# Transposing k of five tiles by DMA, scaling tile 0 first, and new instruction orders

## The edit

The five steps `kT.0` to `kT.4` leave PE's list and `kTe.0` to `kTe.4` leave ScalarE's; `dk.0` to `dk.4` join SyncE's list and `kTv.0` to `kTv.4` join VectorE's. The transposing DMA of k now also waits until the staging use of its buffer is over. VectorE does the statistics and the scaling of tile 0 (`bn.0 agg.0 xn.0`) before it turns to tile 1, and ScalarE computes the scale of tile 0 (`lnx.0 rsx.0`) before the first sign pass (`sg.0`). All other lists are reordered, among them the order of loads on SyncE, the order of the weight pieces, and the order of the last steps of tile 15. The beginnings of the lists, and the one change of code:

```diff
 PE_ORDER = """
-xnT.0 f0_0.0 xnT.1 f0_1.0 xnT.2 f0_0.1 xnT.3 f0_1.1 f0_0.2 f0_1.2 f0_2.2 f0_2.1 f0_3.2 f0_0.3 f0_1.3 f0_2.0 f0_3.0
...
-k0.2 k1.1 v0.4 kT.0 k0.4 kT.2 sc.0 k1.3 v1.0 qT.2 qT.4 k0.1 k1.4 sc.2 v1.1 kT.1 v0.0 k0.3 sc.1 kT.4 xnT.5 v0.2 v1.2
-kT.3 av.0 q0.5 sc.3 k1.5 q1.5 p1.0 av.1 p0.0 f1.5 f0.5 av.2 k0.5 v0.5 sc.4 p1.1 p0.1 v1.4 v0.3 p1.2 sc.5 v1.5 p0.2
...
+xnT.0 f0_0.0 xnT.1 f0_0.1 xnT.2 xnT.3 f0_1.1 f0_1.0 f0_0.2 f0_1.2 f0_2.0 f0_2.1 f0_3.1 f1_0.1 f1_1.1 xnT.4 f0_3.0
...
+f0_2.3 f0_3.3 f1.4 f1_3.2 f0.4 q0.1 q0.0 q0.2 q0.3 q1.1 q1.2 q1.3 q1.0 q1.4 q0.4 k1.3 qT.3 qT.0 k1.2 k1.0 qT.4 qT.2
+v0.4 k0.0 qT.1 k0.1 k1.1 v1.0 k0.2 v0.1 k0.4 sc.0 k0.3 xnT.5 v0.0 v1.3 sc.2 q1.5 v1.1 av.0 k1.4 sc.1 k1.5 v0.2 p1.0
+p0.0 sc.3 f1.5 v1.2 av.1 q0.5 sc.4 v1.4 f0.5 v1.5 av.2 p1.1 p0.1 k0.5 v0.5 p1.2 v0.3 p0.2 av.4 q0.6 v0.6 f1.6 av.3
...
 ACT_ORDER = """
-sg.0 lnx.0 rsx.0 xnTe.0 lnx.1 lnx.2 rsx.1 rsx.2 sg.4 lnx.3 rsx.3 sg.1 lnx.4 rsx.4 xnTe.1 sg.5 xnTe.2 sg.2 xnTe.3 sg.3
...
+lnx.0 rsx.0 sg.0 xnTe.0 lnx.1 rsx.1 sg.4 sg.1 lnx.2 rsx.2 xnTe.1 sg.5 lnx.3 rsx.3 xnTe.2 sg.2 xnTe.3 sg.3 lnx.4 rsx.4
...
 DVE_ORDER = """
-bn.0 agg.0 bn.1 xn.0 bn.2 agg.1 agg.2 bn.3 xn.2 agg.3 bn.4 xn.1 agg.4 wr.0 xn.3 xn.4 wr.1 wr.4 wr.3 wr.6 wr.2 wr.13
...
+bn.0 agg.0 xn.0 bn.1 agg.1 bn.2 xn.1 agg.2 bn.3 xn.2 agg.3 xn.3 bn.4 agg.4 xn.4 wr.0 wr.2 wr.3 wr.5 wr.1 wr.14 wr.7
...
 SP_ORDER = """
-x.0 stf.0 x.1 x.2 stf.4 x.3 x.4 stf.1 stq.0 stf.5 stf.2 stf.3 stq.1 stq.4 stf.6 stq.3 stf.7 stq.6 stq.2 stq.13 stq.7
-stq.5 stq.11 stq.8 stq.14 x.5 stq.15 stq.12 stq.10 stq.9 c.1 dP.0 dv.1 dv.0 dP.1 dP.2 da.0 dv.2 dP.3 da.1 dq.5 y.0
...
+x.0 stf.0 x.1 stf.4 x.2 stf.1 x.3 stf.5 stf.2 x.4 stf.3 stf.6 stq.0 stq.2 stf.7 stq.3 stq.5 stq.1 stq.14 stq.7 stq.4
+stq.6 stq.15 stq.13 stq.9 stq.12 x.5 stq.8 stq.11 stq.10 c.1 dk.0 dk.1 dk.2 dP.0 dv.0 dk.3 dP.2 da.0 dv.1 dk.4 dP.1
+y.0 dP.3 da.1 dv.2 x.6 dq.5 dP.4 da.2 dv.4 y.1 dx.6 dk.5 dv.3 x.7 da.4 y.2 dv.5 da.3 x.8 dx.7 dP.5 dq.6 dk.6 dx.8 dk.7
...
@@ SyncE's list, the case of dq and dk @@
                     if t >= back:
                         sync.wait_ge(done_t, CT[('sc', t - back)])
+                    if h == 'k':
+                        wait_unstaged(sync, 'kT', t)
                     dst = qT_sb[t % R] if h == 'q' else kT_sb[t % RK]
                     sync.dma_start_transpose(out=dst[:, :].rearrange("p (c j) -> p c j", j=128),
```

More of the change, by code:

```diff
@@ L41 @@
 PE_ORDER = """
-xnT.0 f0_0.0 xnT.1 f0_1.0 xnT.2 f0_0.1 xnT.3 f0_1.1 f0_0.2 f0_1.2 f0_2.2 f0_2.1 f0_3.2 f0_0.3 f0_1.3 f0_2.0 f0_3.0
-f0_3.1 f0_2.3 f1_0.1 f0_3.3 f1_0.2 f1_1.2 f1_0.3 f1_1.3 f1_1.1 f1_2.1 xnT.4 f1_2.3 f1_0.0 f1_1.0 f1_3.1 f1_2.0 f1_2.2
-f1_3.2 f0.4 f1_3.3 f1_3.0 f1.4 q0.3 q0.0 q0.2 q0.1 q1.3 q1.0 q1.1 q1.2 qT.0 qT.3 q1.4 q0.4 k1.0 k1.2 qT.1 v0.1 k0.0
-k0.2 k1.1 v0.4 kT.0 k0.4 kT.2 sc.0 k1.3 v1.0 qT.2 qT.4 k0.1 k1.4 sc.2 v1.1 kT.1 v0.0 k0.3 sc.1 kT.4 xnT.5 v0.2 v1.2
-kT.3 av.0 q0.5 sc.3 k1.5 q1.5 p1.0 av.1 p0.0 f1.5 f0.5 av.2 k0.5 v0.5 sc.4 p1.1 p0.1 v1.4 v0.3 p1.2 sc.5 v1.5 p0.2
@@ L47 @@
[L47 to L51, removed]
@@ L52 @@
-q0.15 k1.15 v1.15 q1.15 sc.14 v1.14 v0.15 p0.12 f0.14 av.13 p1.11 av.14 p1.12 sc.15 f1.14 p0.13 p0.14 PT.15 p1.14
-av.15 p1.13 f1.15 aT.15 f0.15 p3.15 p0.15 p2.15
+xnT.0 f0_0.0 xnT.1 f0_0.1 xnT.2 xnT.3 f0_1.1 f0_1.0 f0_0.2 f0_1.2 f0_2.0 f0_2.1 f0_3.1 f1_0.1 f1_1.1 xnT.4 f0_3.0
+f1_2.1 f0_2.2 f0_3.2 f1_0.0 f1_0.3 f0_0.3 f0_1.3 f1_3.1 f1_1.0 f1_2.0 f1_3.0 f1_0.2 f1_1.2 f1_2.2 f1_1.3 f1_2.3 f1_3.3
+f0_2.3 f0_3.3 f1.4 f1_3.2 f0.4 q0.1 q0.0 q0.2 q0.3 q1.1 q1.2 q1.3 q1.0 q1.4 q0.4 k1.3 qT.3 qT.0 k1.2 k1.0 qT.4 qT.2
@@ new lines @@
+v0.4 k0.0 qT.1 k0.1 k1.1 v1.0 k0.2 v0.1 k0.4 sc.0 k0.3 xnT.5 v0.0 v1.3 sc.2 q1.5 v1.1 av.0 k1.4 sc.1 k1.5 v0.2 p1.0
+p0.0 sc.3 f1.5 v1.2 av.1 q0.5 sc.4 v1.4 f0.5 v1.5 av.2 p1.1 p0.1 k0.5 v0.5 p1.2 v0.3 p0.2 av.4 q0.6 v0.6 f1.6 av.3
+f0.6 p1.4 sc.5 q1.6 k1.6 p0.3 k0.6 k0.7 v0.7 k1.7 v1.7 f0.7 av.5 p0.4 f1.7 sc.6 v1.6 p1.3 q1.7 q0.7 v0.8 av.6 q0.8
+p1.5 p0.5 k1.8 sc.7 p0.6 q1.8 k0.8 v1.8 av.7 f1.8 f0.8 p1.6 k0.9 q0.9 q1.9 sc.8 k1.9 v0.9 f0.9 v1.9 p1.7 p0.7 av.8
+f1.9 q0.10 q1.10 sc.9 k0.10 k1.10 p0.8 p1.8 v0.10 v1.10 av.9 f0.10 f1.10 q0.11 q1.11 sc.10 k0.11 k1.11 p0.9 p1.9 v0.11
@@ L54 @@
+av.10 v1.11 f0.11 f1.11 q0.12 q1.12 sc.11 k0.12 k1.12 p0.10 p1.10 v0.12 v1.12 av.11 f0.12 f1.12 q0.13 q1.13 sc.12
+k0.13 k1.13 v0.13 f0.13 k0.14 f1.13 v0.14 p1.11 av.12 k1.14 q0.14 q1.14 k0.15 p1.12 k1.15 sc.13 q1.15 v1.14 v1.13
+sc.14 q0.15 v0.15 v1.15 av.13 p0.11 av.14 p0.12 f1.15 sc.15 f1.14 p0.13 p1.13 PT.15 p0.14 av.15 f0.14 p1.14 aT.15
+f0.15 p2.15 p0.15 p3.15
 """
 ACT_ORDER = """
-sg.0 lnx.0 rsx.0 xnTe.0 lnx.1 lnx.2 rsx.1 rsx.2 sg.4 lnx.3 rsx.3 sg.1 lnx.4 rsx.4 xnTe.1 sg.5 xnTe.2 sg.2 xnTe.3 sg.3
@@ L59 @@
[L59 to L73, removed]
@@ L74 @@
-sk1.14 lk0.14 ek0.14 vE0.13 lk1.14 ek1.14 si1.13 sq1.14 lnx.15 lq1.14 rsx.15 eq1.14 vE0.14 ex0.13 si0.13 sq0.14 ex1.13
-lq0.14 eq0.14 sk0.15 lk0.15 sq0.15 ek0.15 lq0.15 sk1.15 eq0.15 vE1.15 lk1.15 ek1.15 sq1.15 ex0.14 vE1.14 ex1.14 lq1.15
-eq1.15 vE0.15 si0.14 ex0.15 ex1.15 si1.14 PTe.15 si1.15 aTe.15 si0.15
+lnx.0 rsx.0 sg.0 xnTe.0 lnx.1 rsx.1 sg.4 sg.1 lnx.2 rsx.2 xnTe.1 sg.5 lnx.3 rsx.3 xnTe.2 sg.2 xnTe.3 sg.3 lnx.4 rsx.4
+sg.6 si0.1 si0.0 xnTe.4 si0.2 sg.7 si1.1 si1.0 si1.3 si0.3 si1.4 si1.2 si0.4 sq0.1 lq0.1 sq0.0 eq0.1 sq0.2 lq0.0 eq0.0
@@ new lines @@
+sq0.3 lq0.2 eq0.2 lq0.3 sq1.1 eq0.3 lq1.1 sq1.2 eq1.1 lq1.2 eq1.2 sq1.3 lq1.3 sq1.0 eq1.3 lq1.0 sq1.4 eq1.0 sq0.4
+lq1.4 eq1.4 lq0.4 sk1.3 eq0.4 lk1.3 sk1.2 ek1.3 sk1.0 lk1.2 ek1.2 lk1.0 vE0.4 ek1.0 sk0.0 lk0.0 ek0.0 sk0.1 sk1.1
+lk0.1 lnx.5 ek0.1 lk1.1 vE1.0 ek1.1 rsx.5 sk0.2 lk0.2 vE0.1 ek0.2 sk0.4 ex1.0 ex0.0 lk0.4 sk0.3 ek0.4 lk0.3 vE0.0
+xnTe.5 ek0.3 vE1.3 ex0.2 sq1.5 ex1.2 vE1.1 lq1.5 eq1.5 sk1.4 lk1.4 ek1.4 ex1.1 ex0.1 sk1.5 vE0.2 lk1.5 ek1.5 ex1.3
+ex0.3 si1.5 vE1.2 sq0.5 ex0.4 ex1.4 lq0.5 vE1.4 eq0.5 si0.5 vE1.5 lnx.6 sk0.5 rsx.6 vE0.5 lk0.5 ek0.5 vE0.3 sq0.6
@@ new lines @@
+vE0.6 lq0.6 eq0.6 si1.6 si0.6 lnx.7 rsx.7 ex1.5 sq1.6 ex0.5 lq1.6 sk1.6 eq1.6 lk1.6 ek1.6 sk0.6 sk0.7 lk0.6 lnx.8
+ek0.6 rsx.8 lk0.7 vE0.7 ek0.7 sk1.7 lk1.7 vE1.7 ek1.7 si0.7 si1.7 ex0.6 ex1.6 vE1.6 sq1.7 lq1.7 sq0.7 eq1.7 lq0.7
+vE0.8 eq0.7 sq0.8 lq0.8 eq0.8 sk1.8 ex1.7 ex0.7 lk1.8 ek1.8 sq1.8 sk0.8 lq1.8 lnx.9 eq1.8 rsx.9 lk0.8 vE1.8 ek0.8
+si1.8 si0.8 lnx.10 rsx.10 sk0.9 sq0.9 lk0.9 ek0.9 lq0.9 sq1.9 eq0.9 ex0.8 lq1.9 sk1.9 eq1.9 ex1.8 lk1.9 vE0.9 ek1.9
+si0.9 vE1.9 si1.9 lnx.11 sq0.10 rsx.11 sq1.10 lq0.10 eq0.10 lq1.10 eq1.10 sk0.10 ex0.9 sk1.10 lk0.10 ex1.9 ek0.10
@@ new lines @@
+lk1.10 ek1.10 vE0.10 vE1.10 si0.10 si1.10 lnx.12 sq0.11 rsx.12 sq1.11 lq0.11 eq0.11 ex0.10 lq1.11 eq1.11 sk0.11 ex1.10
+sk1.11 lk0.11 ek0.11 lk1.11 ek1.11 vE0.11 vE1.11 si0.11 si1.11 lnx.13 sq0.12 rsx.13 sq1.12 lq0.12 eq0.12 ex0.11 lq1.12
+eq1.12 sk0.12 ex1.11 sk1.12 lk0.12 ek0.12 lk1.12 ek1.12 vE0.12 vE1.12 si0.12 si1.12 lnx.14 sq0.13 rsx.14 sq1.13 lq0.13
+eq0.13 lq1.13 sk0.13 eq1.13 ex0.12 ex1.12 sk1.13 lk0.13 ek0.13 vE0.13 lk1.13 ek1.13 si0.13 sk0.14 si1.13 lk0.14 lnx.15
+ek0.14 rsx.15 vE0.14 sk1.14 sq0.14 lk1.14 ek1.14 lq0.14 sq1.14 eq0.14 lq1.14 sk0.15 eq1.14 lk0.15 ek0.15 sk1.15 ex0.13
@@ L77 @@
+ex1.13 lk1.15 sq1.15 ek1.15 vE1.14 lq1.15 eq1.15 vE1.13 ex1.14 ex0.14 sq0.15 vE0.15 lq0.15 eq0.15 vE1.15 si1.15 ex0.15
+ex1.15 si1.14 PTe.15 si0.14 aTe.15 si0.15
 """
 DVE_ORDER = """
-bn.0 agg.0 bn.1 xn.0 bn.2 agg.1 agg.2 bn.3 xn.2 agg.3 bn.4 xn.1 agg.4 wr.0 xn.3 xn.4 wr.1 wr.4 wr.3 wr.6 wr.2 wr.13
-wr.7 wr.5 wr.11 rq0.3 wr.8 rq0.0 wr.14 mq0.3 mq0.0 rq0.2 rq0.1 wr.15 mq0.2 rq1.3 mq0.1 rq1.0 wr.12 rq1.1 mq1.0 mq1.3
-rq1.2 mq1.1 qTe.3 wr.10 mq1.2 rq1.4 wr.9 rq0.4 qTe.0 mq1.4 rk1.0 mq0.4 qTe.1 rk1.2 mk1.0 mk1.2 bn.5 rk0.0 agg.5 rk0.2
@@ L84 @@
[L84 to L98, removed]
@@ L99 @@
-kTv.15 sb0.12 rcp.14 aE0.13 aE1.13 qTe.15 aE1.14 aE0.14 sb1.11 sb1.12 mx0.15 mx1.15 sm0.15 sm1.15 sb0.13 rcp.15 sb0.14
-sb1.14 aE0.15 aE1.15 sb1.13 bg1.15 bx1.15 pg3.15 bg0.15 ga3.15 bx0.15 pg0.15 ga0.15 pg2.15 ga2.15
+bn.0 agg.0 xn.0 bn.1 agg.1 bn.2 xn.1 agg.2 bn.3 xn.2 agg.3 xn.3 bn.4 agg.4 xn.4 wr.0 wr.2 wr.3 wr.5 wr.1 wr.14 wr.7
+wr.4 wr.6 rq0.1 wr.15 wr.13 rq0.0 mq0.1 rq0.2 mq0.0 rq0.3 wr.12 rq1.1 mq0.3 mq0.2 rq1.2 mq1.1 wr.9 mq1.2 rq1.3 wr.11
+rq1.0 mq1.3 wr.10 rq1.4 mq1.0 rq0.4 mq1.4 wr.8 mq0.4 rk1.3 qTe.3 qTe.0 rk1.2 mk1.3 qTe.4 rk1.0 mk1.2 qTe.2 mk1.0 rk0.0
@@ new lines @@
+qTe.1 bn.5 mk0.0 rk0.1 agg.5 rk1.1 mk0.1 mk1.1 xn.5 rk0.2 kTv.0 mk0.2 mx1.0 mx0.0 rk0.4 sm1.0 sm0.0 rk0.3 kTv.2 mk0.4
+rcp.0 kTv.1 mk0.3 mx0.2 mx1.2 sm0.2 rq1.5 sm1.2 aE0.0 aE1.0 mq1.5 kTv.3 rk1.4 mx1.1 mx0.1 mk1.4 sm1.1 sm0.1 rcp.2
+rcp.1 rk1.5 sb1.0 mk1.5 kTv.4 sb0.0 mx1.3 mx0.3 sm1.3 sm0.3 rcp.3 aE1.1 aE0.1 mx0.4 mx1.4 rq0.5 sm0.4 sm1.4 mq0.5
+rcp.4 aE0.2 aE1.2 sb1.1 bn.6 sb0.1 agg.6 rk0.5 xn.6 mk0.5 sb1.2 sb0.2 aE0.4 aE1.4 kTv.5 qTe.5 rq0.6 mq0.6 bn.7 aE1.3
+agg.7 aE0.3 sb1.4 mx1.5 xn.7 mx0.5 sm1.5 rq1.6 sm0.5 rcp.5 rk1.6 mq1.6 sb0.3 mk1.6 bn.8 rk0.6 agg.8 rk0.7 qTe.6 mk0.6
@@ new lines @@
```

(41 more changed lines are left out.)

## The program it belongs to

```python
xn = layernorm(x)                                  # rows of 1024
q, k, v = split(xn @ W_qkv)                        # 16 heads of 64, windows of 64 tokens
q, k = layernorm(q) * gamma + beta, layernorm(k) * gamma + beta   # per head
attn = softmax(einsum('bqhd,bkhd->bhqk', q * (8.0 / 64), k))
s = einsum('bhqk,bkhd->bqhd', attn, v) @ W_proj + b_proj
g = silu(xn @ sign(W_ffn).T)
x = x + s * g
```

## Baseline

| | before |
|---|---|
| time, median of 2 runs (range) | 338.97 us (338.4 to 339.53) |
| the profiled execution's own time | 339.69 us |
| its span, slowest core | 338.1 us |
| span of the 8 cores | 332.2 to 338.1 us |
| PE busy | 306.3 us, 91% |
| DVE busy | 237.7 us, 70% |
| ACT busy | 191.6 us, 57% |
| POOL busy | 107.8 us, 32% |
| chain that ended last: PE, DMA, DVE, issue | 66%, 14%, 7%, 5% |
| DMA, mean rate over the span | 157 GB/s |

### Its profile

The page is one execution under the profiler, slowest core; times in us unless marked ns, Lnnn a source line. Parts: engine busy times, 40 slices in busy tenths (PEclk is TensorE's granted clock), DMA queues, the critical chain, the costliest instruction groups (busy, mean ns, idle before and its releaser), DMA issues.

```text
span 338.1 us, 7937 instructions; the slowest of 8 cores (332.2 to 338.1 us)
## 1 busy us (share of the span) xinstructions
PE 306.3 (91%) x2456; PEld 142.5 (42%) x2456; DVE 237.7 (70%) x387; ACT 191.6 (57%) x370; POOL 107.8 (32%) x101
## 2 busy tenths in 40 slices
PE   0259999999999989999979989999999999999994
PEld 0133444445454434444434434444444444444452
DVE  1484589978769557677648868493949578667756
ACT  2468565458684442727524682847566586955530
POOL 0035789900002355055037004041321400022591
PEclk9999999999999999999999999999999999999999
DMA  5999999994054986692993886564856734435724
GB/s 179 316 348 332 338 312 199 192 158 89 21 64 94 159 146 156 160 177 80 163 193 114 188 161 124 172 126 116 157 133 127 138 89 93 89 66 111 123 80 187
DMA packets 77577, 52.99 MB, mean 157 GB/s; under 512 B 67424, under 2 KB 69728, under 8 KB 77024
## 3 DMA queue, kind: packets, MB, share of 16 engines
q1 hardware_dynamic: 76528, 48.25, 59.1%
q0 software_dynamic: 576, 4.19, 7.6%
q10 hardware_dynamic: 432, 0.04, 0.1%
HBM read 29.92 MB, written 8.39 MB: 113 GB/s over the span
## 4 chain that ended last, share of the span: by engine, by line
PE 66%; DMA 14%; DVE 7%; issue 5%; SPq 3%; ACT 2%; POOL 1%; DVEq 0%; ACTq 0%; POOLq 0%
PE P_A L746 62%; DMA kT_sb<-wqk 4%; DMA x_sb<-x 4%; DMA at_sb<-a_sb 4%; PE P_C L802 2%; PE P_C L771 2%; DVE wmean_sb L508 1%; DMA kT_sb<-qkn 1%; DMA qT_sb<-qkn 1%; PE P_T L755 1%; DVE sumsq L434 1%; SPq L347 1%; DVE qkn L445 1%; SPq L313 1%; POOL wqkv_sb L392 1%
## 5 line engine op out<-in xcount | busy, mean ns | idle before, releaser
L746 PE MATMUL P_A<-wqkv_sb,xnT 128*128 128x512 bf16 x768 | 174.1, 379 | 2.3 <-DVE qkn L445 1.7
L746 PEld LDWEIGHTS P_A<-wqkv_sb,xnT 128*128 128x128 bf16 x768 | 72.7, 98 | 89.3 <-issue 5.6
L401 POOL TENSOR_TENSOR s_bf<-s_bf,g_sb 128x512 bf16<-128x512 bf16 x30 | 35.0, 1170 | 189.3 <-DVE s_bf L502 174.6
L434 DVE TENSOR_REDUCE sumsq<-sq_sb 128x8 f32<-128x512 f32 x64 | 43.4, 679 | 30.5 <-ACT sq_sb L590 30.2
L746 PE MATMUL P_A<-wfs_sb,xnT 128*128 128x512 bf16 x256 | 60.4, 385 | 2.2 <-ACT xnT L583 1.2
L746 PE MATMUL P_A<-wproj_sb,at_sb 128*128 128x512 bf16 (+1 forms) x264 | 59.0, 373 | 3.7 <-DMA at_sb<-a_sb 2.7
L590 ACT ACTIVATE sq_sb<-P_A 128x512 f32<-128x512 f32 x64 | 37.8, 591 | 30.6 <-PE P_A L746 23.6
L445 DVE TENSOR_TENSOR qkn<-P_A,rstd 128x512 bf16<-128x512 f32 x64 | 43.5, 683 | 3.9 <-ACT rstd L602 3.8
L746 PEld LDWEIGHTS P_A<-wproj_sb,at_sb 128*128 128x128 bf16 x264 | 24.9, 98 | 33.2 <-issue 6.3
L746 PEld LDWEIGHTS P_A<-wfs_sb,xnT 128*128 128x128 bf16 x256 | 24.3, 98 | 31.1 <-issue 4.2
L407 POOL TENSOR_TENSOR x_sb<-s_bf,x_sb 128x512 f32<-128x512 bf16 x30 | 35.6, 1191 | 3.2
(11 more groups left out here) (63 smaller groups left out, 218.1 us busy)
## 6 DMA issues: line engine op xcount, KB each, us to landing
x_sb<-x SPq DMA_DIRECT2D x16, 512.0 KB, 5.2
y<-x_sb SPq DMA_DIRECT2D x15, 512.0 KB, 2.9
wqkv_sb<-wv POOLq DMA_DIRECT2D x2, 1024.0 KB, 12.2
wproj_sb<-wproj POOLq DMA_DIRECT2D x2, 1024.0 KB, 14.6
...
```

Source lines behind the costliest of these rows:

```text
L401: ins = gpsimd.tensor_tensor(out=s_bf[t % 2][:, c], in0=s_bf[t % 2][:, c], in1=g_sb[t % NG][:, c], op=ALU.mult)
L434: return vector.tensor_reduce(out=sumsq[t % RS][:, i * 8:(i + 1) * 8], in_=sq_sb[slot_sq[(g, t)]][:, :].rearrange("p (h d) -> p h d", d=64 ...
L746: ins = tensor.matmul(out=P_A[bank_a[(n, t)]][:, 0:hi - lo], lhsT=src[:, k * 128:(k + 1) * 128], rhs=w[:, k * 512 + lo:k * 512 + hi], star ...
```

## On the chip

The kernel now needs 0.94% more time.

The changed kernel took 342.61 us (median of 11 runs) against 339.64 us (10 runs of the kernel before on the same chip). The ratio is 1.0094, 95% interval 1.0074 to 1.0114: slower by about 3 us. The ratio leaves out one run of 362.78 us, a slow state in which the cores of one die ran at a lower granted clock. The profiled execution took 342.38 us, its slowest core spans 340.8 us.

What follows compares the result with a forecast made beforehand. The prediction took TensorE (PE) to bound the kernel, with 66% of the span. It summed 338.97 - 2.5 (start) - 2.5 (k transposes) + 1 (charge) to about 335 us, range 330 to 340 us.

Steps and rivals of the forecast that it cites:

- the 4.15 us that was assumed: Replacing five PE transposes of k: each DMA transpose takes near 4.15 us, a latency hidden if enough other matmuls stand between.
- PE bounds the kernel, gains must come early: Whole kernel: TensorE has 66% of the span; time shortens only where it idles or does unneeded work, both early.
- The k transposes: Five transposes of k leave TensorE: worth 3 us at most, 2.5 counted, against a 1 us charge.
- charge for hidden latency: Five DMA transposes and five VectorE passes of 0.56 us, with DMA and VectorE busy and SyncE waits ahead: 1 us charged.
- The strongest way to the other side: First tiles' scores: late k transposes make TensorE wait two to three times 4 us, about 344 us; no chance of its own.
- the 0.05: Whole kernel: the chance given to slower by over 2%.
- the 0.75 for within 2%: Whole kernel: the chance given to a time within 2% of the kernel before.
- The start: Scaling of tile 0 before the first transposes could begin some 4 us earlier; 2.5 us counted as kept, since weights come late.
- The new orders at the end: End of the program: structure kept, new orders there counted as zero.

## Review

### Why the prediction was wrong

The forecast was 335 us, 330 to 340; the kernel took 342.6 us, 0.9% more than before where 1.2% less was forecast. The main cause: the first transpose of k by DMA runs beside the two 1 MB loads of the projection weight, takes 10.7 us instead of the 4.15 us that was assumed, and PE's fixed order cannot go on. PE waits 5.3 us for the scores of tile 0 and then runs at half clock. With the loads left out and nothing else changed, the transpose is scaled from 4.3 us after its issue, PE waits for k not at all, and the kernel takes 337.0 us, 0.9926 of the kernel before, instead of 342.6 us and 1.0094. With k put back on PE and the loads kept it takes 337.8 us, 0.9861; with k on PE and no loads 337.9 us, 0.9958. So moving k to DMA costs 2.3% (7.9 us) with the loads, and without them shows no clear change (0.3% less, and the intervals overlap).

What this costs locally can be read from two traces. From the issue of the first k transpose to the second set of scores on PE the changed kernel takes 20.6 us (75.89 to 96.44), without the loads 12.4 us (76.99 to 89.34): 8.2 us. Of these 5.3 are the wait and some 2.9 the half clock after it. In the whole time the loads cost 5.7 us (1.0094 less 0.9926, of 339.6), uncertain by some 3 us, since the two ratios come from different sets of runs; whether later waits absorb the rest is not shown.

Point by point:

- *PE bounds the kernel, gains must come early.* Right; so must losses.
- *The k transposes: minus 2.5 us on PE, plus 1 us of charge for hidden latency.* This charge is the step that failed. For the net of the two, -1.5 us, the runs showed +7.9 us (1.0094 less 0.9861, of 339.6) with the loads, and about -1 us, not clear of noise, without. (The 7.9 us compare two sets of runs. Within one set, the kernel with the loads asked for earlier, whose wait is that of the changed kernel, took 345.6 us and the one with k on PE 337.8 us, 7.7 us less.) The prediction read the DMA share of 0.95 between 60 and 80 us and the 4.15 us of a transpose at 122 us, where no weight is being loaded, and used the second in the place of the first; in the full stretch the transpose took 10.7 us. If the 2.5 us on PE were saved as forecast, the charge was some 10 us instead of 1 (an estimate, 7.9 plus 2.5).
- *The strongest way to the other side: transposes late in a crowded DMA stretch, scores waiting two to three times 4 us, about 344 us.* Its direction and its place were right: the transposes met a crowded DMA stretch and the scores waited. But it was one wait of 5.3 us and not two or three of 4 us, so it is partly luck that 344 us comes near the 342.6 us measured. The range of 330 to 340 us left this case out, and the 0.05 stood for a loss of over 2%, which neither 344 us nor the measured time reaches; the 0.75 for within 2% came true with the sign turned. The half clock after the wait (2.9 us beside 5.3 us, half as much again) was not in the sum.
- *The start: 2.5 us kept of 4.* The first transposes of x on PE begin 2.9 us earlier in the mean of the cores, but little is kept, as the count of dense matmuls below shows.
- *The new orders at the end: zero.* All new orders together, the start among them, are worth something: with k back on PE the kernel took 0.9861 of the kernel before in one set of runs and, without the projection loads, 0.9958 in another; its medians, 337.8 and 337.9 us, agree, and it is the kernel before that differs between the sets (342.1 and 339.4 us). Which of the orders gains it, no run separates.

Dense matmuls that the traces hold up to a time, mean of the eight cores, from the windows of that source line (a few records can be missing; one takes about 0.22 us):

| up to us | 70 | 80 | 90 | 100 | 130 | 145 | 300 |
|---|---|---|---|---|---|---|---|
| before | 190.2 | 229.9 | 267.0 | 300.9 | 418.5 | 483.0 | 1148.0 |
| after | 190.9 | 234.6 | 251.9 | 288.4 | 409.6 | 464.0 | 1137.5 |
| after, k on PE | 191.8 | 235.1 | 271.6 | 302.9 | 427.0 | 490.1 | 1157.0 |
| after, no projection loads | 189.5 | 233.5 | 273.1 | 312.1 | 428.2 | 483.6 | 1154.4 |
| after, k on PE and no projection loads | 192.9 | 234.8 | 271.0 | 303.2 | 426.5 | 488.0 | 1156.5 |

At 70 us all are level within 4 matmuls: the earlier start is gone. That the weights set the pace till then is likely (the DMA engines' share is 0.99 to 1.01 from 10 to 60 us in the kernel before) but was not tried. Between 80 and 90 us the changed kernel does 17 matmuls where the others do 36 to 40. At 100 us the kernel without loads, k by DMA, leads the one with k on PE by 9 matmuls, 2 us: that is about the gain predicted for taking the transposes off PE. By 145 us it is gone again. Windows of these two kernels on their slowest cores, k by DMA first, both without the loads (columns as above: PE, PEld, DVE, ACT, POOL, granted clock, DMA share, GB/s):

```profile
130.00:140.00 10.00, 8.16 (x91) 3.54 (x91) 4.75 (x8) 2.29 (x5) 2.95 (x3) 0.83 0.95 171
```

```profile
130.00:140.00 10.00, 9.66 (x104) 4.45 (x105) 6.86 (x11) 4.64 (x8) 3.91 (x4) 1.00 0.97 198
```

With k by DMA, PE then waits 1.8 us for the transposed x of a later tile, and the clock falls once more. The chain of that kernel shows the transpose:

```profile
126.28 5.70 DMA xnT<-xnbf
```

With k on PE the same transpose is issued at 127.52 us, lands 3.7 us later, and PE waits 0.2 us. On the eight cores it takes 5.7 to 5.8 us with k by DMA and 3.6 to 3.8 us with k on PE; at 3.7 us it would have been in time for PE in both, so its longer flight makes the wait. Why it is longer stays open. With k by DMA all eight cores wait 1.8 to 2.1 us at this matmul, but the clock falls on only two of them, the slowest included. So even undisturbed the change of k gains no more than about 0.3% (0.9926 beside 0.9958, and the intervals overlap). That the next bound is this transpose of x was read from the traces and not tried by a run.

The Trainium skill, "DMA: Bandwidth & Descriptors", section "SWDGE vs HWDGE vs iDMA", says that GpSimd's transfers and SyncE's feed different internal queues of the same DMA engines, which take turns between them. The runs agree: separate queues did not keep the transpose from taking 10.7 us beside the loads, and with the loads held back the two queues moved 199 packets each between 90 and 100 us.
